# A linear-attention layer with a quantised FFN on eight cores: order and size of weight transfers, k's moves, and ScalarE table loads

## The edit

The wqa weights come in eight pieces of one contraction chunk instead of four of two, and the first projections go one contraction chunk at a time. The broadcast of vb is issued after the first half of wv, that of ob after wo, and the first two xr loads wait for the halves of wo. Conversions go one a slot, so they last until slot 30 instead of slot 16. The pair loads 2 to 4, with the x1_fm load behind them, are issued in slot 29, after the move of chunk 30's k, instead of in slot 28 before it. The last chunk of each sequence has its k no longer turned, moved and copied (nothing read its k_tm). ScalarE runs one-column dummy activations: a Sqrt before the roots of slots 28 to 31 and a Silu after those of slots 27 to 30, so that tables are loaded there.

```diff
+def turns(G):
+    return G - G // 16
...
-                for st in range(4):
-                    e.wait_ge(sem["xs%d" % st], 16)
-                    e.wait_ge(sem["wqa%d" % st], 16)
+                for kc in range(DC):
+                    if kc % 2 == 0:
+                        e.wait_ge(sem["xs%d" % (kc // 2)], 16)
+                    e.wait_ge(sem["wqa%d" % kc], 16)
                     for j in range(8):
-                        for kc in (2 * st, 2 * st + 1):
-                            ins = e.matmul(ps[:, j, :], wqa[:, kc, j, :], x_fm[:, 0, kc, :],
-                                           start=(kc == 0), stop=(kc == DC - 1))
+                        ins = e.matmul(ps[:, j, :], wqa[:, kc, j, :], x_fm[:, 0, kc, :],
+                                       start=(kc == 0), stop=(kc == DC - 1))
...
-                if G + 2 < CHUNKS:
+                if G + 2 < CHUNKS and (G + 2) % 16 < 15:
                     turn_k(G + 2)
...
                 square(G)
+                if G > CHUNKS - 5:
+                    e.activation(spare[:, G % 4:G % 4 + 1], eps[:], AF.Sqrt)
                 root(G)
-                if G + 1 < CHUNKS:
+                if CHUNKS - 5 <= G < CHUNKS - 1:
+                    e.activation(spare[:, 4 + G % 4:5 + G % 4], eps[:], AF.Silu)
+                if G + 1 < CHUNKS and (G + 1) % 16 < 15:
                     k_tokens(G + 1)
...
-                e.dma_start(out=wqa[:, 2 * st:2 * st + 2, :, :], in_=wqa_h[st],
-                            max_dma_last_dim=8192).then_inc(sem["wqa%d" % st], 16)
+                for kc in (2 * st, 2 * st + 1):
+                    e.dma_start(out=wqa[:, kc, :, :], in_=wqa_h[kc],
+                                max_dma_last_dim=8192).then_inc(sem["wqa%d" % kc], 16)
...
-            e.dma_start(out=vb_bc[:], in_=vb_h.partition_broadcast(P)).then_inc(sem["vb"], 16)
             for n2 in range(2):
                 e.dma_start(out=wv[:, n2, :, :], in_=wv_h[n2],
                             max_dma_last_dim=8192).then_inc(sem["wv%d" % n2], 16)
+                if n2 == 0:
+                    e.dma_start(out=vb_bc[:], in_=vb_h.partition_broadcast(P)).then_inc(sem["vb"], 16)
             load_x_fm(1)
-            e.dma_start(out=ob_bc[:], in_=ob_h.partition_broadcast(P)).then_inc(sem["ob"], 16)
             for n2 in range(2):
                 e.dma_start(out=wo[:, n2, :, :], in_=wo_h[n2],
                             max_dma_last_dim=8192).then_inc(sem["wo%d" % n2], 16)
+            e.dma_start(out=ob_bc[:], in_=ob_h.partition_broadcast(P)).then_inc(sem["ob"], 16)
...
                 if G >= 3:
-                    convert(2 * (G - 3))
-                    convert(2 * (G - 3) + 1)
+                    convert(G - 3)
...
             move_k(0)
-            e.wait_ge(sem["wv1"], 16)
+            move_k(1)
+            e.wait_ge(sem["wo0"], 16)
             load_xr(0)
-            move_k(1)
+            e.wait_ge(sem["wo1"], 16)
             load_xr(1)
             for G in range(CHUNKS):
                 if G == CHUNKS - 6:
                     load_x1f(0)
-                if G == CHUNKS - 4:
+                if G == CHUNKS - 3:
                     e.wait_ge(sem["proj"], 24 * TILES)
                     load_pair(2)
                     load_pair(3)
                     load_pair(4)
                     load_x1f(1)
-                if G + 2 < CHUNKS:
+                if G + 2 < CHUNKS and (G + 2) % 16 < 15:
                     move_k(G + 2)
```

More of the change, by code:

```diff
@@ L33 @@
     "const", "cols", "vb", "ob", "wo0", "wo1", "xf0", "xf1", "xr0", "xr1", "tm0", "tm1", "fm0", "fm1",
-    "xs0", "xs1", "xs2", "xs3", "wqa0", "wqa1", "wqa2", "wqa3", "wqb0", "wqb1", "wqb2", "wqb3", "wv0", "wv1",
+    "xs0", "xs1", "xs2", "xs3", "wqa0", "wqa1", "wqa2", "wqa3", "wqa4", "wqa5", "wqa6", "wqa7", "wqb0", "wqb1", "wqb2", "wqb3", "wv0", "wv1",
     "cv2", "cv3", "cv4", "cv5", "cvd",
@@ L130, in build_core_program @@
     xT_h = nc.dram_tensor("xT", [TILES, P, DC, 512], F32, kind="ExternalInput").ap()
-    wqa_h = nc.dram_tensor("wqa", [4, P, 2048], F32, kind="ExternalInput").ap()
+    wqa_h = nc.dram_tensor("wqa", [DC, P, D], F32, kind="ExternalInput").ap()
     wqb_h = nc.dram_tensor("wqb", [4, P, DC * 256], F32, kind="ExternalInput").ap()
@@ L201, in build_core_program @@
     eps, _ = at("eps", [P, 1], F32)
+    spare, _ = at("spare", [P, 8], F32)
     stats, _ = at("stats", [P, 3, 8], F32)
@@ L243, in first_projections @@
             def first_projections():
-                for st in range(4):
-                    e.wait_ge(sem["xs%d" % st], 16)
-                    e.wait_ge(sem["wqa%d" % st], 16)
+                for kc in range(DC):
+                    if kc % 2 == 0:
+                        e.wait_ge(sem["xs%d" % (kc // 2)], 16)
+                    e.wait_ge(sem["wqa%d" % kc], 16)
                     for j in range(8):
-                        for kc in (2 * st, 2 * st + 1):
-                            ins = e.matmul(ps[:, j, :], wqa[:, kc, j, :], x_fm[:, 0, kc, :],
-                                           start=(kc == 0), stop=(kc == DC - 1))
-                        if st == 3:
+                        ins = e.matmul(ps[:, j, :], wqa[:, kc, j, :], x_fm[:, 0, kc, :],
+                                       start=(kc == 0), stop=(kc == DC - 1))
+                        if kc == DC - 1:
                             ins.then_inc(sem["proj"], 1)
@@ L346, in update_state @@
                     return
-                e.wait_ge(sem["ktev"], G + 1)
+                e.wait_ge(sem["ktev"], turns(G) + 1)
                 if g == 0:
@@ L469, in turn_k @@
             def turn_k(t):
-                T, c = t // 4, t % 4
+                T, c, n = t // 4, t % 4, turns(t)
                 for N in (24 * T + 6, 24 * T + 7):
@@ L474, in turn_k @@
                     e.wait_ge(sem[name], count)
-                if t > 1:
-                    e.wait_ge(sem["kl%d" % (t % 2)], 256 * (t // 2))
-                e.transpose(kz[:, t % 2, :].rearrange("p (j f b) -> p j f b", j=4, b=32),
+                if n > 1:
+                    e.wait_ge(sem["kl%d" % (n % 2)], 256 * (n // 2))
+                e.transpose(kz[:, n % 2, :].rearrange("p (j f b) -> p j f b", j=4, b=32),
                             qk[T % 2][:, 8:16, c * P:(c + 1) * P].rearrange("p f (j a) -> p j f a", a=32),
@@ L649, in k_tokens @@
             def k_tokens(G):
-                e.wait_ge(sem["kl%d" % (G % 2)], 256 * (G // 2 + 1))
-                if G > 0:
-                    e.wait_ge(sem["S"], s_evacs(G) // 2)
+                n = turns(G)
+                e.wait_ge(sem["kl%d" % (n % 2)], 256 * (n // 2 + 1))
+                if n > 0:
+                    e.wait_ge(sem["S"], n)
                 e.activation(k_tm[:].rearrange("p (f i b) -> p f i b", f=DC, b=32),
-                             kl[:, G % 2, :, :].rearrange("p i (f b) -> p f i b", b=32),
+                             kl[:, n % 2, :, :].rearrange("p i (f b) -> p f i b", b=32),
                              AF.Copy).then_inc(sem["ktev"], 1)
@@ L789, in move_k @@
             def move_k(t):
-                e.wait_ge(sem["kz"], t + 1)
-                if t > 1:
-                    e.wait_ge(sem["ktev"], t - 1)
+                n = turns(t)
+                e.wait_ge(sem["kz"], n + 1)
+                if n > 1:
+                    e.wait_ge(sem["ktev"], n - 1)
                 for i in range(4):
                     for j in range(4):
-                        e.dma_start(out=kl[32 * j:32 * j + 32, t % 2, i, :],
-                                    in_=kz[32 * i:32 * i + 32, t % 2, 256 * j:256 * j + 256],
-                                    ).then_inc(sem["kl%d" % (t % 2)], 16)
+                        e.dma_start(out=kl[32 * j:32 * j + 32, n % 2, i, :],
+                                    in_=kz[32 * i:32 * i + 32, n % 2, 256 * j:256 * j + 256],
+                                    ).then_inc(sem["kl%d" % (n % 2)], 16)
             def store_x1(G):
@@ L865, in _ @@
                 store_x1(G)
-            e.wait_ge(sem["ktev"], CHUNKS)
+            e.wait_ge(sem["ktev"], turns(CHUNKS))
             e.wait_ge(sem["op"], CHUNKS)
@@ L901 @@
     bias = np.asarray(L0_attn_Wqkv_b, np.float32)
-    wqa = np.ascontiguousarray(wqkv[D:2 * D].reshape(8, P, 4, 2, P).transpose(2, 4, 3, 0, 1)).reshape(4, P, 2048)
+    wqa = np.ascontiguousarray(wqkv[D:2 * D].reshape(D, DC, P).transpose(1, 2, 0))
     wqb = np.ascontiguousarray(wqkv[:D].reshape(4, 256, DC, P).transpose(0, 3, 2, 1)).reshape(4, P, DC * 256)
```

## The computation

```python
def attn(x, Wqkv_w, Wqkv_b, out_w, out_b):           # 16 heads of 64
    qkv = x @ Wqkv_w.T + Wqkv_b
    q, k, v = ...
    k = k / 8
    scores = einsum('bhld,bhmd->bhlm', q, k)
    y = einsum('bhlm,bhmd->bhld', scores * causal, v)  # no softmax
    return y @ out_w.T + out_b

def ffn(x, w_gate, w_up, w_down):                     # int32 weights / 127
    return (silu(x @ wg.T) * (x @ wu.T)) @ wd.T

x = layernorm(x + attn(x))     # x: (16, 2048, 1024) f32
x = layernorm(x + ffn(x))      # hidden 3072
```

## Where the time went without the edit

| | us |
|---|---|
| median of 3 timed runs (lowest, highest) | 1666.5 (1555.13, 1710.18) |
| the profiled execution's own time | 1553.91 |
| its span (slowest core of 8; the fastest 1543.0) | 1552.3 |
| TensorE (PE) busy | 1501.4 (97%) |
| VectorE (DVE) busy | 488.3 (31%) |
| ScalarE (ACT) busy | 393.2 (25%) |
| GpSimd (POOL) busy | 177.7 (11%) |
| mean granted TensorE clock of the slowest core | 0.993 |

### Its profile

How to read it: one execution, slowest core, us unless ns; L and a number is a source line. 1 busy time by engine, 2 the same in 40 slices (tenths; PEclk the granted TensorE clock), 3 DMA queues, 4 the chain that set the end, 5 groups by cost and what they waited for, 6 DMA issues and landing times.

```text
span 1552.3 us, 22533 instructions; the slowest of 8 cores (1543.0 to 1552.3 us)
## 1 busy us (share of the span) xinstructions
PE 1501.4 (97%) x8306; PEld 705.7 (45%) x8402; DVE 488.3 (31%) x838; ACT 393.2 (25%) x613; POOL 177.7 (11%) x161
## 2 busy tenths in 40 slices
PE   5899999999999979999999999999999999999998
PEld 2345454544545434444444444444444444444443
DVE  1445656556565532112121121112111211112112
ACT  1134243333424342121121122113112112112111
POOL 3023223231222110000000000000000000000001
PEclk9999999999999989999999999999999999999999
DMA  9967989996424736220030021011012002002001
GB/s 138 181 152 162 186 150 157 182 164 125 124 74 114 218 100 198 95 82 1 17 91 3 1 68 41 1 62 48 0 42 68 1 28 82 1 9 74 0 1 55
DMA packets 76587, 127.86 MB, mean 82 GB/s; under 512 B 12480, under 2 KB 45248, under 8 KB 75456
## 3 DMA queue, kind: packets, MB, share of 16 engines
q1 hardware_dynamic: 66240, 89.97, 19.6%
q0 software_dynamic: 10096, 36.18, 16.1%
q10 hardware_dynamic: 144, 0.26, 0.0%
HBM read 120.59 MB, written 48.23 MB: 109 GB/s over the span
## 4 chain that ended last, share of the span: by engine, by line
PE 87%; DMA 5%; SPq 4%; issue 1%; POOL 1%; ACT 1%; DVE 1%; another core or an unknown queue 0%; POOLq 0%; DVEq 0%; ACTq 0%
PE ps L289 21%; PE ps L395 21%; PE ps L274 20%; PE ps L232 11%; PE ps L366 6%; PE ps L239 6%; SPq L796 3%; DMA wv_bf<-wv 2%; DMA xr<-x 1%; DMA kl<-kz 1%; SPq L817 1%; PE ps L315 1%; PE ps L338 1%; PE ps L384 1%; PE ps L330 1%
## 5 line engine op out<-in xcount | busy, mean ns | idle before, releaser
L289 PE MATMUL ps<-x_fm,wgu 128*128 128x512 bf16 x1536 | 366.1, 381 | 5.2 <-ACT silu_s L628 5.2
L274 PE MATMUL ps<-x_fm,wgu 128*128 128x512 bf16 x1536 | 363.2, 379 | 0.0
L395 PE MATMUL ps<-wd_bf,h_fm 128*128 128x512 bf16 x1457 | 319.5, 379 | 1.6
L447 DVE TENSOR_TENSOR h_fm<-silu_s,ps 128x512 bf16<-128x512 bf16 x192 | 132.1, 688 | 496.8 <-PE ps L289 461.2
L628 ACT ACTIVATE silu_s<-ps 128x512 bf16<-128x512 f32 x192 | 114.6, 597 | 483.4 <-PE ps L274 483.2
L289 PEld LDWEIGHTS ps<-x_fm,wgu 128*128 128x128 bf16 x1536 | 150.6, 98 | 188.0 <-issue 9.0
L274 PEld LDWEIGHTS ps<-x_fm,wgu 128*128 128x128 bf16 x1536 | 150.5, 98 | 182.1 <-issue 1.6
L395 PEld LDWEIGHTS ps<-wd_bf,h_fm 128*128 128x128 bf16 x1488 | 145.6, 98 | 175.6
L641 ACT ACTIVATE sqs<-h1f 128x1024 bf16<-128x1024 f32 x63 | 66.4, 1054 | 393.2 <-DVE h1f L498 287.9
L728 POOL TENSOR_SCALAR h1f<-h1f,stats 128x1024 f32<-128x1024 f32 x31 | 37.0, 1194 | 907.1 <-DVE stats L551 907.1
L366 PE MATMUL ps<-wo_bf,y_fm 128*128 128x512 bf16 x508 | 116.7, 383 | 4.5 <-DMA wo_bf<-wo 4.3
(11 more groups left out here) (70 smaller groups left out, 723.8 us busy)
## 6 DMA issues: line engine op xcount, KB each, us to landing
xr<-x SPq DMA_DIRECT2D x32, 512.0 KB, 8.2
out<-h1f SPq DMA_DIRECT2D x31, 512.0 KB, 2.7
kl<-kz SPq DMA_DIRECT2D x512, 16.0 KB, 4.5
x1t_scr<-x_tm SPq DMA_DIRECT2D x32, 256.0 KB, 9.1
x1y_scr<-x1y SPq DMA_DIRECT2D x32, 256.0 KB, 5.7
wgu_scr<-wgu POOLq DMA_DIRECT2D x16, 512.0 KB, 12.8
x_fm<-x1y_scr SPq DMA_DIRECT2D x32, 256.0 KB, 5.5
wgu<-wgu_scr SPq DMA_DIRECT2D x4, 2048.0 KB, 15.8
```

Of the source, the lines that this page charges most:

```text
L274: ins = e.matmul(ps[:, b, :], pairs[hc // 4][:, 0, kc, (hc % 4) * P:(hc % 4 + 1) * P], x1_fm[:, f % 2, :, kc, :], start=(kc == 0), stop=(k ...
L289: ins = e.matmul(ps[:, b, :], pairs[hc // 4][:, 1, kc, (hc % 4) * P:(hc % 4 + 1) * P], x1_fm[:, f % 2, :, kc, :], start=(kc == 0), stop=(k ...
L395: ins = e.matmul(ps[:, b + n2, :], h_fm[:, hc, cc * P:(cc + 1) * P], wd[:, hc, n2 * 512:(n2 + 1) * 512], start=(hc == 0), stop=(hc == H3C ...
L447: e.tensor_tensor(h_fm[:, hc, :], silu_s[:, n % 2, :], ps[:, up_bank(f, hc), :], ALU.mult).then_inc(sem["h"], 1)
```

## Timing with the edit

Faster: a run takes 1.1% less time than it did.

The changed kernel took 1539.03 us (median of 4, 1537.86 to 1539.63). Its ratio to the kernel before is 0.9886, 95% interval [0.9862, 0.991]: 0.9 to 1.4 per cent faster. The fastest execution of the kernel before took 1555.13 us.

The account below looks back on a forecast made before the run. TensorE was taken to bound the kernel, so only waits at two places could come back: 5.5 + 7 + 1.5 = 14 us off the profiled 1553.9 us gave 1540 us, range 1530 to 1552.

Parts of the forecast that it names:

- the start: First 90 us: smaller wqa pieces about 2 us, later ob and xr loads most of wo's 4.3; 5.5 us counted.
- the attention's end: Gate and up slots: chunk 30's k move first, chunk 31's dropped; 7 us back for the whole stretch.
- the conversions: Fewer conversions a slot may remove other small k_tm waits: 1.5 us.
- the move of k: Chunk 30's sixteen moves, issued only at 536.13 behind the x1_fm load, make the long k_tm wait (5.5 us once).
- the clock: Between 520 and 560 us, granted clock 0.93: 7.1 us idle, "and some more at the lower clock", given no size.
- The tables: Attention's end: table loads move about as much as they save, because the loaded-ahead Silu now delays k_tm.
- The strongest way to a slower kernel: Last slots: delayed pair loads meet last conversions, chunk 31's xr queues behind 7 MB, stalls lengthen; 1562 us.

Follow-up runs that it names:

- the first experiments: Follow-up runs of the changed kernel with one part undone; the first listed issues the pair and x1_fm loads in slot 28 again: 1549.40 us, ratio to before 0.9941.

## Afterwards

### Why the prediction was right in its sum and wrong in its terms

**The sum.** A time of 1540 us was forecast, 14 us under the profiled execution of before, and 1539.03 us was measured. That the sum came out is luck, twice over. Its three terms were 5.5 us for the start, 7 for the attention's end and 1.5 for the conversions; by the means of the eight cores they were 2.0, 9.0 and 3.1, so one error hides two others. And its base, 1553.9 us, was a quick execution of the kernel before, which took a median of 1557.47 us beside the first experiments: base and gain were both too small, by about 4 us each. Against the 1666.5 us in the table of before the forecast would read as a gain of 7.6 per cent, which no run bears out; 0.9886 [0.9862, 0.991] was measured.

**The main cause.** The prediction named the move of k (16 small transfers a chunk) that stands behind the loads of the weight pairs and of x1_fm on SyncE's queue, and this is what the runs show. From the first gate matmul to the first down matmul the mean of the cores fell from 117.9 to 108.9 us, 9.0 of the 14.0 us that their mean span fell. The kernel before with only the later loads and the dropped k of each sequence's last chunk has 108.6 us in that stretch. The conversions come close behind: in the kernel's own time, putting the loads back early costs 10.4 us (1549.40 us) and putting two conversions a slot back costs 9.1 us (1548.08 us).

**The attention's end was under-sized.** Moving chunk 30's k ahead of the loads and dropping chunk 31's move were priced together at 7 us, from the 7.1 us that TensorE stood idle between 520 and 560 us. The window leaves out the 3.9 us idle in the 30 us after it, and it counts waits that stay: 4.4 us are left after the change. These two errors nearly cancel, as on the profiled cores the waits of the stretch fell from 11.1 to 4.4 us. The step that failed is the clock, which was named and given nothing: the stretch fell from 119.7 to 110.3 us there, and the 2.7 us that the waits don't cover are mostly matmuls that ran slower, at a granted clock of 0.93 between 520 and 560 us and 0.92 in the 30 us after it, against 0.96 and 1.00 in the changed kernel.

**The two parts hang together, which the prediction did not say.** With the loads put back ahead of chunk 30's move, and chunk 31's still dropped, the stretch takes 119.0 us: TensorE waits 10.14 us for k_tm. With the loads late but chunk 31's k still moved it takes 117.4 us: that move then lies behind the loads, and TensorE waits 9.81 us for silu_s, because ScalarE copies a k_tm that nothing reads before it comes to the silu. In the changed kernel the loads must be behind every k move, which takes both parts. In both trials one conversion a slot ran beside the loads, and the x1_fm issues took longer than in the kernel before (18.5 to 25.7 against 14.1 to 16.6 us by core); what either part alone gives without that was not tried.

**The conversions were under-sized.** Issuing one a slot instead of two was given 1.5 us, for small k_tm waits. The mean from chunk 2 to the first gate fell by 3.1 us, and putting two a slot back into the changed kernel cost 5.6 us of that mean and about 9 us of the kernel's time (1548.08 against 1539.03 us), because the slowest core counts and the cores then lie between 408.4 and 418.0 us. One core shows how: between 160 and 215 us the DMA share is 1.00, TensorE is busy 47.58 of 55 us with one wait of 7.42 us for k_tm, and the granted clock is 0.91; with one a slot it is busy for all 55 us at a DMA share of 0.64. The step that failed was to read the traffic's price from the waits of one core: the k_tm waits between chunk 2 and slot 28 were 1.5 us on it, and 0.3 to 4.4 us on the eight cores of the same execution. The Trainium skill says on its page "Trainium Kernel Development and Optimization", section Key Constraints, that DMAs issued from SyncE, ScalarE and GpSimd run on the same 16 DMA engines and interleave; this trace agrees: the median k transfer, issued from SyncE, took 3.3 us with one of GpSimd's conversions a slot and 4.9 us with two, each on its slowest core.

**The start was over-sized.** It was given 5.5 us: about 2 for smaller wqa pieces and most of 4.3 for wo. The mean of the cores gained 1.7 us until the first matmul with wqb (32.2 to 30.4 us), 4.0 until chunk 1's attention begins, and only 2.0 until chunk 2's. Two steps failed. The 4.3 us of waiting for wo belonged to the slowest core; the eight cores had 2.4 us on average, from 0 to 4.3, and still 1.2 after. And the xr loads put behind wo were priced as free. The first residual then waits 7.92 us for them, ScalarE's copy to k_tm comes after it, and TensorE waits 1.2 to 1.6 us in slot 1 on every core. With only the xr loads put back ahead of wo, chunk 1 begins 1.9 us later, slot 1 is 1.7 us shorter, and the kernel takes 1539.11 us: this part of the change is worth nothing. What is worth what among the rest of the start (wqa pieces, vb, ob) was not taken apart.

**The tables were judged rightly.** They were said to move as much as they save. Without the tables loaded ahead the stretch from the first gate to the first down matmul takes 108.6 against 108.9 us; TensorE waits 4.27 us without and 4.40 us with them. Loading Silu's table at once after the root puts 1.28 us ahead of the k_tm copy that TensorE needs first.

**The strongest way to a slower kernel** was that xr of chunk 31 would queue behind 7 MB of loads and stall the last slots. The condition came true and the price did not. GpSimd waited 18.64 us for that xr, until 564.14 us, and finished chunk 30's normalisation at about 568.0 us, 3.3 us before VectorE's transpose of it began at 571.33. TensorE lost nothing by it.

### What to carry to other kernels

On a queue that is served in order, ask of each small urgent transfer what bulk stands ahead of it, and of bulk which urgent transfer comes last; if one is left behind, the whole stall stays, so undoing parts one by one shows each as worth the whole. Take the price of traffic from all cores, as the slowest sets the time and another core may be the slowest after. When a load is moved back to let another go first, follow what reads it: here a later xr came back as a later k_tm through three engines.

### What the runs showed of the hardware

**Issues that stand still.** On SyncE's queue four issues of x1_fm behind three pair loads of 2 MB each took 23.59 us; the same four issues took 4.01 us at 480.65 us, with no pair load ahead, and the issue of a 256 KB store on this queue mostly shows 0.3 to 0.5 us. The rows look as if an issue stands still until enough of what is ahead of it has drained; in any case a transfer behind it is late before it is even issued.

**TensorE's clock after a wait.** Eight matmuls of 128x512 take 1.89 us in the timeline. After the 9.81 us wait of the kernel that keeps chunk 31's k they took 3.57 us, and the granted clock between 570.73 and 574.30 us is 0.50, the lower of the two levels (1.2 against 2.4 GHz); the next eight took 2.45 us. So this wait cost about 2.2 us more than itself. In the changed kernel TensorE waited 1.62 us before 528.86, and the next eight took 1.90 us at a granted clock of 1.00; it waited 1.62 us again before 546.46, and the next eight took 3.58 us at 0.52. What made the difference was not tried.

**The table load.** A load of a table takes 1.28 us and the next activation starts at once (ScalarE, timeline after):

```profile
524.37 0.19 ACT L647 ACTIVATION_READ_ACCUMULATOR sqs<-h1f 128x1 f32 x1
524.58 1.28 ACT L684 ACT_TABLE_LOAD   x1
525.87 0.20 ACT L684 ACTIVATE spare<-eps 128x1 f32<-128x1 f32 x1
```

The Trainium skill, page "ScalarE: Activation LUTs", section What ACT_TABLE_LOAD costs, gives about 1283 ns for the load, which agrees, and a drain of about 1380 ns besides, which these rows do not show: 0.02 us lie between the instruction before and the load, and 0.01 us behind it. The measurement decides here.
